# One feed-forward weight block fewer, and straight code in place of loops, in a two-stage transformer kernel

**Profiler page.** One profiled execution on the slowest core, in us unless ns is written; L12 is line 12 of the kernel. 1 busy time (PEld: TensorE's weight loads), 2 busy tenths in 40 slices (PEclk: granted clock), 3 DMA queues, 4 the chain that ended last, 5 costly groups with the idle time before them and its releaser, 6 DMA issues.

```text
span 4417.3 us, 102412 instructions
## 1 busy us (share of the span) xinstructions
PE 4126.3 (93%) x36868; PEld 3333.3 (75%) x36928; DVE 2975.3 (67%) x5876; ACT 2944.3 (67%) x7273; POOL 2199.6 (50%) x2168
## 2 busy tenths in 40 slices
PE   5999999999999679999999999999999999999998
PEld 3776676776777558888888888877888888787886
DVE  3888787877888756666655656655666666666664
ACT  3666666666666457777776767776767676777775
POOL 3888898988988723333333333322333333333332
PEclk8999999999999989999999999999999999999999
DMA  5543444433444110000000000000000000000000
GB/s 105 70 67 62 59 71 64 68 61 55 72 69 61 30 42 17 16 14 17 19 17 14 16 19 17 16 26 13 26 22 22 26 21 22 21 26 21 21 23 24
DMA packets 175140, 160.26 MB, mean 36 GB/s; under 512 B 22175, under 2 KB 173558, under 8 KB 174582
## 3 DMA queue, kind: packets, MB, share of 16 engines
q1 hardware_dynamic: 174582, 153.04, 18.8%
HBM read 52.31 MB, written 25.17 MB: 18 GB/s over the span
## 4 chain that ended last, share of the span: by engine, by line
PE 32%; issue 14%; ACT 7%; DVE 7%; POOL 5%; POOLq 0%; SPq 0%; DVEq 0%; DMA 0%; ACTq 0%
PE b_X L1451 7%; PE b_F L1524 4%; PE b_M L1577 4%; PE b_F L1604 4%; PE b_S L1476 3%; PE b_M L1496 3%; PE b_S L1485 3%; ACT b_p L1213 2%; PE b_M L1568 1%; DVE b_mx L1260 1%; PE b_S L1467 1%; ACT L1181 1%; POOL b_t L993 1%; DVE b_ss L1239 1%; ACT b_hn L1097 1%
## 5 line engine op out<-in xcount | busy, mean ns | idle before, releaser
L1213 ACT ACTIVATE b_p<-b_S,b_nb,b_rn 128x256 f32<-128x256 f32 (+1 forms) x1024 | 537.0, 534 | 268.2 <-DVE b_nb L1263 264.2
L255 POOL TENSOR_TENSOR a_z<-a_p 128x1024 f32<-128x1024 f32 x256 | 604.3, 2360 | 213.8 <-ACT a_p L342 212.7
L342 ACT ACTIVATE a_p<-a_S 128x512 f32<-128x512 f32 x1024 | 528.3, 602 | 218.3 <-PE a_S L532 215.1
L1451 PE MATMUL b_X<-b_wqkv,b_hT 128*128 128x512 f32 x2304 | 648.1, 417 | 1.3 <-DVE b_hT L1287 1.3
L1524 PE MATMUL b_F<-b_hnT,b_w 128*114 128x256 f32 (+1 forms) x4608 | 627.8, 285 | 5.7 <-issue 5.7
L1524 PEld LDWEIGHTS b_F<-b_hnT,b_w 128*114 128x114 f32 (+1 forms) x4608 | 572.7, 177 | 18.5 <-issue 6.1
L991 POOL TENSOR_TENSOR b_t<-b_t 128x512 f32<-128x512 f32 x128 | 164.4, 1285 | 660.7 <-DVE b_t L1237 660.7
L1451 PEld LDWEIGHTS b_X<-b_wqkv,b_hT 128*128 128x128 f32 x2304 | 416.5, 190 | 100.1 <-issue 21.8
L426 DVE TENSOR_TENSOR a_p<-a_p,a_O 128x1536 f32<-128x1536 f32 x256 | 447.0, 1746 | 4.3 <-ACT a_O L319 3.9
L1272 DVE TENSOR_SCALAR b_a<-b_F,w_b 114x256 f32<-114x256 f32 (+1 forms) x384 | 183.5, 478 | 376.1 <-ACT b_g L1124 375.9
L400 DVE TENSOR_REDUCE a_low_max<-a_S 128x128 f32<-128x1024 f32 x256 | 313.3, 1224 | 178.4 <-PE a_S L522 166.0
(11 more groups left out here) (154 smaller groups left out, 8874.3 us busy)
## 6 DMA issues: line engine op xcount, KB each, us to landing
a_q<-a_parts SPq DMA_DIRECT2D x256, 128.0 KB, 5.0
a_k<-a_parts SPq DMA_DIRECT2D x256, 128.0 KB, 5.0
a_x<-in_x SPq DMA_DIRECT2D x16, 512.0 KB, 4.1
a_xr<-in_x SPq DMA_DIRECT2D x64, 128.0 KB, 4.5
x_after_heads<-a_n SPq DMA_DIRECT2D x64, 128.0 KB, 4.8
b_x<-x_after_heads SPq DMA_DIRECT2D x16, 512.0 KB, 3.9
x_after_layer<-b_xo SPq DMA_DIRECT2D x32, 256.0 KB, 2.3
b_x<-x_after_layer SPq DMA_DIRECT2D x16, 512.0 KB, 3.9
```

Source lines behind the costliest of these rows:

```text
L255: nc.gpsimd.tensor_tensor(z8[:], e[:, 0:8], e[:, 8:16], ALU.add).then_inc(s_zt, 1)
L342: nc.scalar.activation(probs[u % NE][:, hs], S[:, hs], ACT.Exp, scale=HDIM ** -0.5).then_inc(s_exp, 1)
L1213: last = nc.scalar.activation(probs[hf][:, i, keys(w_)], SB[:, i, keys(w_)], ACT.Exp, bias=nb[hf][:, i:i + 1], scale=rn[w_ % 2][:, h:h + 1 ...
L1451: last = nc.tensor.matmul(X[i][:], hT_of(k, a), wqkv[:, b, k, i * INNER:(i + 1) * INNER], start=(k == 0 and (a, b) == PART_PAIRS[0]), stop ...
```

**Starting point.**

| | before |
|---|---|
| median of three runs | 4416.64 us (4410.34 to 4419.21) |
| profiled execution, span | 4417.3 us |
| instructions | 102412 |
| busy over the span | PE 4126.3 us (93%), DVE 2975.3 (67%), ACT 2944.3 (67%), POOL 2199.6 (50%) |
| PE busy in a stretch of the heads | 282.44 us of 100 to 400 us |
| PE busy in a stretch of the layers | 165.76 us of 2390 to 2560 us |
| F matmuls of L1524 | x4608, 627.8 us busy |
| chain in the second layer, one recurring piece ("4.76 issue") | starts at 3243.12, 3332.41, 3419.49, 3508.71, 3595.83 us: 89.29, 87.08, 89.22, 87.12 us apart |
| instruction queues q8 and q14 | 5.31 MB and 1.92 MB |

**Reference program.**

```python
x = _layernorm(x + attn(x, Wq, bq, Wk, bk, Wv, bv, Wo, bo))   # softmax over queries, 16 heads
x0 = x
for l in range(2):                       # DEPTH
    h = shift_token(x)                   # second half of the channels from the token before
    q, k, v = split(h @ wqkv[l])         # 256 -> 3 * 512
    ...                                  # l2norm, rotary, windows of 128 with the one before
    x = x + o @ wo[l]
    h = shift_token(x)
    h = (h - mu) / sqrt(var + 1e-05) * ln_g[l] + ln_b[l]
    a, g = split(h @ w1[l] + b1[l], 2)   # values and gates, HID = int(256 * 4 * 2 / 3) = 682 each
    x = x + (a * gelu(g, approximate=False)) @ w2[l] + b2[l]
out = _layernorm(x0 + x)
```

**Change tried.** The hidden width of 682 is cut in five chunks of 128 and a rest of 42. The full chunks keep a group of matmuls for the values and one for the gates. The rest has one group: its weight block has the 42 value columns, a gap of 22 zeros and the 42 gate columns, so that the values come out on partitions 0 to 41 and the gates on 64 to 105 of the same bank half, where ScalarE reads them. The columns of `w1` are put in this order ahead of the launch. Both stages run all their sequences in straight code. The small row table `srow` now lies in the memory of `t2[0]`, which is used only later.

```diff
     def sequences(engine, one):       # the heads
-        one(0, 0, 0)
-        with engine.Fori(0, (SEQS - 4) // 2) as i:
-            one(2 * i + 1, 1, i)
-            one(2 * i + 2, 0, i + 1)
-        for n in range(SEQS - 3, SEQS + 1):
+        for n in range(SEQS + 1):
             one(n, n % 2, n // 2)
...
-HC = -(-HID // CHUNKS)
-LAST = HID - (CHUNKS - 1) * HC
+HC = P
+FULL = (CHUNKS - 1) * HC
+LAST = HID - FULL
+GATE_AT = P // 2
+W1_COLS = 2 * FULL + GATE_AT + LAST
...
-    w1 = sb("w1", [P, 2, CT, 2 * HID], F32R)
+    w1 = sb("w1", [P, 2, CT, W1_COLS], F32R)
...
     def sequences(engine, one):       # the layers
-        def peeled(n):
+        for n in range(ALL_SEQS + 2):
             one(n, n % 2, n // 2, lambda d: (n + d) // SEQS)
-
-        for n in range(4):
-            peeled(n)
-        for layer, first, end in ((0, 4, SEQS - 2), (1, SEQS + 2, 2 * SEQS - 2)):
-            with engine.Fori(0, (end - first) // 2) as i:
-                for j in range(2):
-                    one(2 * i + (first + j), j, i + first // 2, lambda d: layer)
-            for n in range(end, end + 4):
-                peeled(n)
...
-            nc.scalar.activation(g_sb[w_ // 2][0:rows, c], F[i % 2][0:rows, 1], ACT.Identity,
+            gates = F[i % 2][0:rows, 1] if c < CHUNKS - 1 else F[i % 2][GATE_AT:GATE_AT + rows, 0]
+            nc.scalar.activation(g_sb[w_ // 2][0:rows, c], gates, ACT.Identity,
...
-            size = HC if c < CHUNKS - 1 else LAST
-            for part in range(2):
+            size = HC if c < CHUNKS - 1 else GATE_AT + LAST
+            for part in range(2 if c < CHUNKS - 1 else 1):
                 for k in range(CT):
-                    col = part * HID + c * HC
+                    col = part * FULL + c * HC if c < CHUNKS - 1 else 2 * FULL
...
+    def hidden_columns(a):
+        values, gates = a[..., :HID], a[..., HID:]
+        gap = np.zeros(a.shape[:-1] + (GATE_AT - LAST,), a.dtype)
+        return np.concatenate([values[..., :FULL], gates[..., :FULL], values[..., FULL:], gap, gates[..., FULL:]], axis=-1)
```

More of the change, by code:

```diff
@@ L699, in start_layer_loads @@
 def start_layer_loads(engine, dst, w, layer, sem):
-    full = (CHUNKS - 1) * HC
     def load(out, src):
@@ L706, in start_layer_loads @@
     load(dst["o"][:], w["wo2"][layer].rearrange("(k p) o -> p k o", p=P))
-    load(dst["w2"][0:HC, 0:CHUNKS - 1], w["w2"][layer, 0:full].rearrange("(k p) o -> p k o", p=HC))
-    load(dst["w2"][0:LAST, CHUNKS - 1], w["w2"][layer, full:HID])
+    load(dst["w2"][0:HC, 0:CHUNKS - 1], w["w2"][layer, 0:FULL].rearrange("(k p) o -> p k o", p=HC))
+    load(dst["w2"][0:LAST, CHUNKS - 1], w["w2"][layer, FULL:HID])
     load(dst["w2"][LAST:LAST + 1, CHUNKS - 1], w["b2"][layer:layer + 1])
@@ L740, in layers @@
     tab = [sb("tab0", [P, TILES, 4, LDIM]), base_tab]
-    srow = [sb(f"srow{i}", [P, 4, LDIM]) for i in range(LAYERS)]
     mask = [sb(f"mask{i}", [P, 2, P], BF16) for i in range(2)]
@@ L756, in layers @@
     t2 = [sb(f"t2{i}", [P, LHEADS, LDIM]) for i in range(2)]
+    srow = [t2[0][:, 4 * i:4 * i + 4] for i in range(LAYERS)]
     ss = sb("ss", [P, 2 * LHEADS])
@@ L854, in split_weights @@
     def split_weights(j):
-        dst, cols = (wqkv, 3 * INNER) if SPLITS[j][0] == "wqkv" else (w1, 2 * HID)
+        dst, cols = (wqkv, 3 * INNER) if SPLITS[j][0] == "wqkv" else (w1, W1_COLS)
         return raw[:, :, 0:cols], dst[:, HIGH], dst[:, LOW]
@@ L1296, in _ @@
             for t in range(TILES):
-                nc.vector.tensor_tensor(tab[layer][:, t], base_tab[:, t], srow[layer][:], ALU.mult).then_inc(s_tab, 1)
+                nc.vector.tensor_tensor(tab[layer][:, t], base_tab[:, t], srow[layer], ALU.mult).then_inc(s_tab, 1)
         dve.wait_ge(s_tab, LAYERS * TILES)
@@ L1666 @@
         "bv": g["attn_bv"], "bo": g["attn_bo"],
-        "wqkv": g["ffn_wqkv"], "wo2": g["ffn_wo"], "w1": g["ffn_w1"], "w2": g["ffn_w2"],
+        "wqkv": g["ffn_wqkv"], "wo2": g["ffn_wo"], "w1": hidden_columns(g["ffn_w1"]), "w2": g["ffn_w2"],
         "b1": on_partitions(g["ffn_b1"].reshape(LAYERS, 2, HID), HC), "b2": g["ffn_b2"],
```

**Outcome.** Run time went down by 1.6%.

The changed kernel takes 4342.3 us (median of 4 runs, 4340.75 to 4345.47), the kernel before 4415.3 us in the same comparison: the ratio is 0.9836, with a 95% interval of 0.9822 to 0.985. That is 73 us less, where 93 were forecast.

What follows compares the result with a forecast made beforehand. The prediction took TensorE to be close to the bound in both stages. Blocks 45, layer loops 28 and heads loop 30 made 103 us saved; less about 10 us for waits, it forecast 4324 us, range 4300 to 4362.

Steps and rivals of the forecast that it cites:

- The heads' loop: Heads stage: straight code takes away five jumps back, where TensorE stands still in five waits that nothing releases; 30 us.
- The layers' loops: Layers stage: an iteration of two sequences loses 3.0 us in the first layer, 2.2 in the second; 28 us altogether.
- the prediction's way to end slower: Straight code has a fetch stall at every sequence, 192 us against 58 now; about 4506 us; chance of slower 0.02.
- The blocks: First feed-forward product: eleven groups of six matmuls per half sequence instead of twelve, 0.71 us in 64 halves; 45 us.
- waits on the other engines: Waits on ScalarE and VectorE that come up behind TensorE's shorter stream; about 10 us taken off the gain.

**Why the prediction was right, and where it was wrong.**

The change made the kernel 73 us faster (4415.3 to 4342.3 us). Main cause: the straight code. With it alone the kernel took 4358.2 us, 57 us less. The eleven blocks alone, with loops, took 4411.4 us, 4 us less, and behind the straight code they are worth the other 16 us. The forecast was 4324 us, 18 us too low, within its range of 4300 to 4362.

- **The heads' loop was put at 30 us, from five waits of TensorE that nothing released.** Right: with the straight code alone the steady part of the layers began 30.4 us earlier in the trace, and those waits were gone. What the Trainium skill says agrees ("Runtime: NRT & Kernel Launch", section "Instruction fetch mechanics"): prefetch of instructions is sequential, and a taken branch out of the window waits for a fetch.
- **The layers' loops were put at 28 us, from the distance of a recurring piece of the chain in looped and straight sequences.** Right: 30.4 us. The kernel before held its own control in the first layer, because it ran some sequences in straight code (85.53 us each) and some in a loop (174.0 us for two). In the second layer the prediction took the shorter of two looped sequences (87.08 us) for one in straight code, which gave 2.2 us an iteration; straight ones take 86.75 us, so it was 2.9. That straight code might bring a fetch stall in each sequence, the prediction's way to end slower, didn't happen: the steps of the first layer are even to 0.1 us, and the instruction queue q8 moved less (4.77 MB where it moved 5.31).
- **The blocks were put at 45 us, because TensorE was said to be close to the bound, so that what shortens its stream shortens the span.** Wrong, and this is the step that failed: they are worth 16 us. The matmuls did go at the price computed (TensorE's busy time of that product fell by 45 us), and 128-column weights cost nothing more than 114-column ones (286 and 285 ns a matmul). But only 10 us were taken off for waits on the other engines, and nothing for what the new rest of 42 does to the second product. Two things took the gain.
- **First, TensorE doesn't pace the layers alone, though it was busy for 166 of 170 us.** In the tiles with the rest block a chain on the other engines is as long: row maxima, exponentials, v copy, gate and value of the rest block, scaling of k, statistics, normalisation, and TensorE's transposes of the normalised tile at its end. With the second product's last block padded to 128 rows, so that no short block disturbs, the 1.42 us of TensorE's work that go in a sequence brought, on straight code, 0.59 us in the first layer (85.51 to 84.92 us) and 0.58 in the second (86.75 to 86.17), some 19 us for 32 sequences. Two runs on this padded kernel (4336.4 us) show the cause. Five more matmuls taken out at the place of the change, 38 us of TensorE's time, gave 4331.9 us and no shorter sequence (84.89 us against 84.92); the wait for the normalised tile grew from 15.2 to 32.1 us. Gate and value of the rest block, on ScalarE and VectorE, made 0.47 us shorter together, with TensorE untouched, gave 4311.2 us, and the transposes of the normalised tile, 0.51 us behind those before them, then came 0.22 us behind. The kernel before showed the sign of it, in a row that the prediction didn't use: TensorE waited for this tile 31 times there, 23.2 us in all.
- **Second, a cost was put at nothing: the remainder of 42.** The old last block of the second product had 113 rows, the new one 43 (42 and the bias). The product and the transposes behind it take 0.34 us longer a tile, 43 us of TensorE's time over 128 tiles, nearly what the blocks had freed. The rows alone, put in the kernel before, made it 32 us slower (4447.1 us). Padding the block in the changed kernel, though, gave back only 6 us (4336.4 us), because there the other chain was the longer one by then: a sequence of the first layer fell from 85.28 to 84.92 us and one of the second stayed at 86.17. So the short block did not eat most of the gain by itself; what TensorE would have saved without it, it would for the most part have waited.

In the profiled executions the blocks bring 15.4 us on straight code. Of these 9.0 us lie behind the start of the layers' steady part (0.23 us in each sequence of the first layer, 0.58 in the second, less a little at the ends), and 6.4 ahead of it; with the blocks alone, in loops, 5.4 us lie ahead (1743.15 us instead of 1748.51). Part of what lies ahead is two waits for transfers: TensorE waited 25.0 us for the first keys of the heads with straight code alone and 19.6 in the changed kernel, and 21.6 and 19.3 for the first tile of the layers. With the padding the first of these was 22.3, and each is from one execution, so it isn't shown that the blocks are behind them. Nor is it shown why the blocks bring 4 us in the loops and 16 in the straight code.

**What to carry to other kernels.**

A busy share of 97% tells that an engine has little idle time, not that it alone paces: before a saving on it is counted in full, look for its short waits that come back in every round, follow the second longest chain of the same stretch and see how far behind it is. A part of a kernel that already runs in the other form (here the straight sequences beside the loops) is the best source for such a term. When a dimension is cut anew, look at what the remainder becomes everywhere it is used: here the saving as columns of one product came back as a short block of rows in the next.

**What the runs showed of the hardware.**

- A matmul with 43 rows among full ones costs more than a full one. With 113 rows of 128 the last block took 379 ns, with 43 rows 428 ns, and the full-row transposes behind it went from 0.88 to 1.02 us. The timeline of the weight loads tells where, behind the second product of one odd tile in straight code. In the changed kernel they stand still 0.33 us ahead of the 43-row block and again ahead of the transposes (first two lines), where the kernel before has no such gap (last two):

```profile
2672.01 0.29 PEld L1593 LDWEIGHTS b_F<-w_w,b_a 43*128 43x128 f32 x2 [0.33 <-issue]
2672.63 0.86 PEld L1474 LDWEIGHTS b_S<-c_ident,b_p 128*128 128x128 f32 x8 [0.33 <-issue]
```

```profile
2808.63 2.47 PEld L1604 LDWEIGHTS b_F<-w_w,b_a 114*128 114x128 f32 x12
2811.12 1.01 PEld L1485 LDWEIGHTS b_S<-c_ident,b_p 128*128 128x128 f32 x8
```

  The Trainium skill has a rule that would fit ("TensorEngine Tiling (Array Packing)", section "Key Properties"): changing the tiling mode drains TensorE. The two runs with 43 rows would agree with it (0.34 us for going and coming back), but no run here shows that 43 rows are such a change of mode; whether any other number of rows below 113 is free wasn't tried.
- The jumps of the loops cost TensorE 30.1 us in five waits in the heads, some 6 us each. In the layers an iteration of two sequences lost 3.0 us (174.0 us against twice 85.51) and 2.9 us (176.4 against twice 86.75).
- One operation on 42 partitions and 256 columns took 0.47 us on ScalarE and 0.48 on VectorE, on 8 columns 0.27 and 0.22 us: about half of such a short operation does not go with its columns.
